# Layer-0 sampling positions as bytes through DRAM, paired query tiles, and context sums on TensorE

## The edit

Only the first two units of the first batch keep the spreading matmuls. Positions of the others are written as int8 to a DRAM tensor, and come back by 36 transfers, each of which spreads rows of 2 x 512 bytes over the partitions of one head. A head takes 80 rows instead of 79. Tiles 0 to 2 get steps of -1, 0, 1 by ScalarE's Sign, tiles 3 and 4 steps of 0 or 1 by a comparison on VectorE, 1,024 bytes at a time. Values and score products go by two query tiles at once. The product of values and weights writes 2 x NK terms, and all eight context tiles are summed on TensorE. On GpSimd the positions of batch 1 come ahead of its tables. The selection tile loaded at the start has 20 slices instead of 50.

```diff
-RH = KNOTS + 1
+RH = KNOTS + 2
+SYM = (0, 1, 2)
+SPREAD = 2
...
+FETCH = ((0, 2, 5), (1, 0, 2), (1, 2, 5))
+SELS = SPREAD * ZT
+RUNS = [(t, h, max(0, h * RH - t * P), min(P, h * RH + RH - t * P)) for t, (h0, h1) in enumerate(TH) for h in range(h0, h1)]
...
+        places_out = nc.dram_tensor("places", (B, HK, S), I8, kind="Internal").ap()
...
+        ORDER = ((0, 0), (3, 0), (0, 1), (3, 1), (1, 0), (4, 0), (1, 1), (4, 1), (2, 0), (2, 1))
+        LATE_FETCH = (1,)
...
+        def weigh_values(engine, b, q, s):
+            vals = smp[:, b, q, :, :].rearrange("p k (h s d) -> p k s h d", h=H, s=2)[:, :, s, :, :]
+            share = wab[:, q, :, :].rearrange("p (k h) s -> p k s h", k=NK)[:, :, s, :].unsqueeze(3).broadcast_to([P, NK, H, HD])
+            to = terms[:, QT * b + q, :, :].rearrange("p (k s) (h d) -> p k s h d", s=2, h=H)[:, :, s, :, :]
+            return engine.tensor_tensor(to, vals, share, ALU.mult)
...
         def score_product(n):
-            (b, k), q = UNITS[n // QT], n % QT
-            query = qs[:, QT * b + q, :].rearrange("p (h d) -> p h d", h=H).unsqueeze(2).broadcast_to([P, H, 2, HD])
-            return nc.vector.tensor_tensor(sampled(prod[:, n % 4, :]), sampled(bank(4 + q))[:, :, :, 0:HD], query, ALU.mult)
+            (b, k), q = UNITS[n // 2], n % 2 * 2
+            keys = ps[:, 4 + q:6 + q, :].rearrange("p q (n d) -> p q n d", d=2 * HD)[:, :, :, 0:HD]
+            query = query_pairs(b)[:, q:q + 2, :].rearrange("p q (n d) -> p q n d", d=HD)
+            to = prod[:, n % 2 * 2:n % 2 * 2 + 2, :].rearrange("p q (n d) -> p q n d", d=HD)
+            return nc.vector.tensor_tensor(to, keys, query, ALU.mult)
...
+            def store_positions(b):
+                sp.wait_ge(t8_sb, b + 1)
+                sp.dma_start(places_out[b], t8[:, b, :]).then_inc(pos_stored, 16)
+                sp.wait_ge(pos_stored, 16 * (b + 1))
+            def fetch(i):
+                b, k0, k1 = FETCH[i]
+                s0 = NK * b + k0 - SPREAD
+                for t, h, r0, r1 in RUNS:
+                    c = 2 * NK * h
+                    src = places_out[b, c + 2 * k0:c + 2 * k1, :].rearrange("(k o) q -> k (o q)", o=2)
+                    sp.dma_start(raw[r0:r1, s0:s0 + k1 - k0, t, :], src.partition_broadcast(r1 - r0)).then_inc(spread_in[i], 16)
+            store_positions(0)
+            fetch(0)
+            store_positions(1)
+            fetch(1)
+            fetch(2)
...
+            def context_sum_T(t):
+                b, q = t // QT, t % QT
+                for i in range(2 * NK):
+                    ins = mm(ps[:, b, q * P:q * P + P], terms[:, t, i, :], ident,
+                             start=(q == 0 and i == 0), stop=(i == 2 * NK - 1), skip_group_check=True)
+                return ins
...
-                    if u + 1 < len(UNITS):
+                    if u + 1 < SPREAD:
                         for i in range(cuts[q], cuts[q + 1]):
                             spread(u + 1, i)
...
+            for q in range(QT):
+                pe.wait_ge(val_done, q + 1)
+                ins = context_sum_T(q)
+            ins.then_inc(cT_ps, 1)
+            keep_warm(3, identb[:], warm, 1)
             project0(0)
+            pe.wait_ge(val_done, QT + 1)
+            context_sum_T(4)
+            keep_warm(5, identb[:], warm)
+            pe.wait_ge(val_done, QT + 2)
+            context_sum_T(5).then_inc(cT_ps, 1)
+            keep_warm(4, identb[:], warm)
             project0(1)
             pe.wait_ge(wab_done, 3)
+            keep_warm(6, identb[:], warm)
+            for n, t in enumerate((7, 6)):
+                pe.wait_ge(val_dve, n + 1)
+                ins = context_sum_T(t)
...
+            def step_pair(u, t):
+                dve.wait_ge(spread_in[fetch_of(u)], 16 * len(RUNS))
+                dve.wait_ge(smp_ps, 4 * (u - 1))
+                x = steps[:, u % 2, t, :, :].rearrange("p o q -> p (o q)")
+                v.tensor_scalar(x, raw[:, u - SPREAD, t, :], f1("edge")[:, t:t + 1], 0.0, ALU.add, ALU.is_gt).then_inc(step_dve, 1)
...
-            def value_sum(b, q):
-                src = smp[:, b, q, :, :].rearrange("p k (h s d) -> p h d k s", h=H, s=2)[:, :, HD:2 * HD, :, :]
-                return v.tensor_reduce(cr[:, QT * b + q, :].rearrange("p (h d) -> p h d", h=H), src, AX.XY, ALU.add)
...
+            for q in (3, 2):
+                for side in range(2):
+                    ins = weigh_values(v, 1, q, side)
+                ins.then_inc(val_dve, 1)
...
+            def step_pair(u, t):
+                act.wait_ge(spread_in[fetch_of(u)], 16 * len(RUNS))
+                act.wait_ge(smp_ps, 4 * (u - 1))
+                x = steps[:, u % 2, t, :, :].rearrange("p o q -> p (o q)")
+                s.activation(x, raw[:, u - SPREAD, t, :], ACT.Sign, bias=f1("edge")[:, t:t + 1]).then_inc(step_act, 1)
```

More of the change, by code:

```diff
@@ L15 @@
 I32 = mybir.dt.int32
+I8 = mybir.dt.int8
 ALU = mybir.AluOpType
@@ L67 @@
 AT2, N2 = places(LATER)
-SELS = NK * ZT
+FETCH = ((0, 2, 5), (1, 0, 2), (1, 2, 5))
+SELS = SPREAD * ZT
+UNITS = [(b, k) for b in range(B) for k in range(NK)]
+RUNS = [(t, h, max(0, h * RH - t * P), min(P, h * RH + RH - t * P)) for t, (h0, h1) in enumerate(TH) for h in range(h0, h1)]
 def build(nc, x_in, mask_in, pack1_in, pack2_in, coef_in, sel_in, wsel_in, identb_in, w1_in, w2_in, out):
@@ L146, in build @@
         ident = f1("ident")
-        smp = work[:, :].rearrange("p (b q k n) -> p b q k n", b=B, q=QT, k=NK)
+        smp = work[:, 0:B * QT * NK * 256].rearrange("p (b q k n) -> p b q k n", b=B, q=QT, k=NK)
+        terms = work[:, 10240:20480].rearrange("p (j i n) -> p j i n", j=NT, i=2 * NK)
+        raw = work[:, 10240:20480].bitcast(I8).rearrange("p (s t n) -> p s t n", s=len(UNITS) - SPREAD, t=TO)
         ffn = work[:, 0:4 * FJ * T].rearrange("p (a n) -> p a n", a=4)
@@ L151, in build @@
         w1 = work[:, 16384:20480].rearrange("p (e f) -> p e f", f=FF)
-        tv, ta, tb = (work[:, 16384 + i * NT * HK:16384 + (i + 1) * NT * HK].rearrange("p (t n) -> p t n", n=HK)
+        tv, ta, tb = (work[:, 8192 + i * NT * HK:8192 + (i + 1) * NT * HK].rearrange("p (t n) -> p t n", n=HK)
                       for i in range(3))
@@ L199, in build @@
         prod_done, scored = sem("prod_done"), sem("scored")
-        wab_done, val_done, term_done = sem("wab_done"), sem("val_done"), sem("term_done")
-        ctx_done, cT_ps, cT_sb, o_ps = sem("ctx_done"), sem("cT_ps"), sem("cT_sb"), sem("o_ps")
+        wab_done, val_done, val_dve = sem("wab_done"), sem("val_done"), sem("val_dve")
+        cT_ps, cT_sb, o_ps = sem("cT_ps"), sem("cT_sb"), sem("o_ps")
+        pos_stored, t8_sb = sem("pos_stored"), sem("t8_sb")
+        spread_in = [sem(f"spread_in{i}") for i in range(len(FETCH))]
         wqs_done, wdq_done, wT_ps, wT_sb = sem("wqs_done"), sem("wdq_done"), sem("wT_ps"), sem("wT_sb")
@@ L239, in build, with unit_steps, fetch_of, by_head @@
         GROUPS = (range(0, 4), range(4, 6), range(6, 8))
-        UNITS = [(b, k) for b in range(B) for k in range(NK)]
         def dve_makes(n):
-            return n % ZT in DVE_Z.get(n // ZT, DVE_USUAL)
-        def steps_of(n, mine):
-            return sum(dve_makes(i) == mine for i in range(n))
+            return ORDER[n % ZT][0] not in SYM
+        def unit_steps(u, mine):
+            whole = sum(dve_makes(i) == mine for i in range(ZT)) * min(u + 1, SPREAD)
+            return whole + max(0, u + 1 - SPREAD) * sum((t not in SYM) == mine for t in range(TO))
+        def fetch_of(u):
+            b, k = UNITS[u]
+            return [i for i, (b_, k0, k1) in enumerate(FETCH) if b_ == b and k0 <= k < k1][0]
+        def by_head(x):
+            return x.rearrange("p t (c h) -> p t c h", h=HO)
+        def head_first(x):
+            return x.rearrange("p t (h c) -> p t c h", h=HO)
+        def weigh_values(engine, b, q, s):
[3 more added lines that the diff above has]
+            return engine.tensor_tensor(to, vals, share, ALU.mult)
         def chunks(a, k0, k1):
@@ L379, in _ @@
             pe.wait_ge(id_in, 16)
-            pe.wait_ge(qr_sb, 2)
+            pe.wait_ge(qr_sb, 4)
             positions_T(0, 2)
@@ L389, in spread @@
                 n = u * ZT + i
+                t, o = ORDER[i]
                 if n >= 4:
                     mine = dve_makes(n - 4)
[L392 to L400, removed]
+                    pe.wait_ge(step_dve if mine else step_act, sum(dve_makes(j) == mine for j in range(n - 3)))
+                mm(bank(n % 4), sel[0:HK + 1, k * ZT + 2 * t + o, :], tT[:], start=True, stop=True).then_inc(z_ps, 1)
+            def context_sum_T(t):
[4 more added lines that the diff above has]
+                return ins
             def project0(n):
@@ L415, in _ @@
                 for q in range(QT):
-                    if u + 1 < len(UNITS):
+                    if u + 1 < SPREAD:
                         for i in range(cuts[q], cuts[q + 1]):
                             spread(u + 1, i)
[L419 to L424, removed]
```

(173 more changed lines are left out.)

78 lines of the change are left out of this document (22 added, 56 removed).

## The computation

```python
B, S, D = 2, 512, 128; M = 77; H, HD, NK = 16, 8, 5
Qp = q @ Wq.T + bq; K = k @ Wk.T + bk; V = v @ Wv.T + bv
off = (Qp @ Woff.T + boff).reshape(B, S, H, NK).transpose(0, 2, 1, 3)
loc_x = jnp.mod(ref + off + loc, sign_lens)
ix = ((loc_x / (M - 1) * 2.0 - 1.0 + 1.0) * M - 1.0) / 2.0
x0 = jnp.floor(ix); dx = ix - x0
i0 = x0.astype(jnp.int32); i1 = i0 + 1
sk = 0.5 * ((1 - dx) * gather_pad0(Kh, i0) + dx * gather_pad0(Kh, i1))
sv = 0.5 * ((1 - dx) * gather_pad0(Vh, i0) + dx * gather_pad0(Vh, i1))
attn = softmax(einsum('bhqd,bhqkd->bhqk', Qh / sqrt(HD), sk))
ctx = einsum('bhqk,bhqkd->bhqd', attn, sv)
x = x + ctx.reshape(B, S, D) @ Wo.T + bo
```

## The kernel as it stood

| | us |
|---|---|
| median of 3 runs (350.45 to 357.15) | 353.02 |
| profiled execution, its time | 350.27 |
| profiled execution, its span | 348.5 |
| busy: TensorE / VectorE / ScalarE / GpSimd | 299.1 / 267.9 / 196.5 / 123.1 |
| first to last sampling matmul (L437), from the span's start | 30.5 to 99.1 |
| last addition of the layer's attention to the residual (L926) | 123.8 to 124.5 |

### Its profile

How to read it: one execution, slowest core, us unless ns; L and a number is a source line. 1 busy time by engine, 2 the same in 40 slices (tenths; PEclk the granted TensorE clock), 3 DMA queues, 4 the chain that set the end, 5 groups by cost and what they waited for, 6 DMA issues and landing times.

```text
span 348.5 us, 6344 instructions
## 1 busy us (share of the span) xinstructions
PE 299.1 (86%) x2470; PEld 213.5 (61%) x2476; DVE 267.9 (77%) x561; ACT 196.5 (56%) x364; POOL 123.1 (35%) x102
## 2 busy tenths in 40 slices
PE   8788999899655978954888999788999998899993
PEld 7564877678543843421646848547767776577772
DVE  3693887979799876989757988677889989865561
ACT  1258788799310016845115946728577894765750
POOL 2039808382007910000020643301256633425343
PEclk9998999999895999999999999999999999999999
DMA  7800000000000290000000000000000000010000
GB/s 219 327 2 1 4 3 4 2 2 3 2 3 0 86 399 0 0 2 1 0 0 0 2 0 2 1 3 0 0 2 0 0 0 3 1 32 0 0 0 30
DMA packets 3365, 9.87 MB, mean 28 GB/s; under 512 B 315, under 2 KB 2491, under 8 KB 2824
## 3 DMA queue, kind: packets, MB, share of 16 engines
q1 hardware_dynamic: 3336, 9.48, 7.3%
HBM read 8.95 MB, written 0.52 MB: 27 GB/s over the span
## 4 chain that ended last, share of the span: by engine, by line
DVE 39%; PE 34%; issue 11%; ACT 7%; POOL 5%; DMA 2%; POOLq 0%; SPq 0%; ACTq 0%; DVEq 0%
PE ps L437 8%; DVE hidl L1171 4%; PE ps L393 4%; PE ps L546 3%; DVE gmx L976 3%; PE ps L557 3%; DVE xn L887 3%; POOL hidl L1559 3%; POOL yT L1580 2%; DMA maski<-in_mask_row 2%; PE ps L570 2%; PE ps L311 2%; DVE qab L853 2%; PE ps L447 2%; DVE prod L269 2%
## 5 line engine op out<-in xcount | busy, mean ns | idle before, releaser
L1401 ACT ACTIVATE steps<-ps,p 128x512 f32<-128x512 f32 x64 | 44.0, 696 | 19.8 <-PE ps L652 13.7
L437 PEld LDWEIGHTS ps<-tabs,steps 128*128 128x128 bf16 x1200 | 48.2, 100 | 8.8 <-issue 1.2
L1171 DVE TENSOR_TENSOR hidl<-steps,hidh 128x512 fp32r<-128x512 f32 x48 | 38.7, 828 | 17.4 <-ACT hidh L1229 16.7
L1229 ACT COPY work<-ps 128x256 f32<-128x256 f32 (+2 forms) x78 | 36.3, 485 | 23.6 <-PE ps L437 10.4
L437 PE MATMUL ps<-tabs,steps 128*128 128x64 bf16 (+1 forms) x1200 | 49.4, 202 | 0.0
L1274 ACT ACTIVATE steps<-ps 128x512 bf16<-128x512 f32 x81 | 44.5, 624 | 3.8 <-PE ps L393 3.6
L1559 POOL TENSOR_TENSOR hidl<-steps,hidh 128x512 fp32r<-128x512 f32 x16 | 20.6, 1290 | 62.3 <-DVE hidh L1165 62.3
L311 PE MATMUL ps<-wsel,identb 128*128 128x512 bf16 x117 | 29.6, 390 | 11.3 <-DVE gmx L976 7.1
L393 PE MATMUL ps<-tT,sel 81*128 81x512 bf16 x100 | 30.3, 392 | 7.0 <-DVE steps L793 2.9
L1452 POOL TENSOR_TENSOR rstd<-var,mhalf 128x4 f32<-128x4 f32 x8 | 8.1, 1016 | 65.0 <-DVE var L755 64.9
L1229 ACT COPY xT<-ps 128x512 f32<-128x512 f32 (+1 forms) x11 | 6.0, 545 | 41.4 <-PE ps L305 27.8
(11 more groups left out here) (226 smaller groups left out, 624.0 us busy)
## 6 DMA issues: line engine op xcount, KB each, us to landing
work<-in_w SPq DMA_DIRECT2D x2, 2048.0 KB, 9.8
sel<-in_sel SPq DMA_DIRECT2D x1, 1600.0 KB, 10.9
p<-in_pack SPq DMA_DIRECT2D x1, 1184.0 KB, 13.3
p<-in_pack SPq DMA_DIRECT2D x1, 599.5 KB, 5.1
xr<-in_x_rows SPq DMA_DIRECT2D x1, 512.0 KB, 4.1
out<-qs SPq DMA_DIRECT2D x2, 256.0 KB, 3.1
coef<-in_coef SPq DMA_DIRECT2D x1, 385.0 KB
wsel<-in_wsel SPq DMA_DIRECT2D x1, 256.0 KB, 13.5
```

What stands on the lines that cost most here:

```text
L437: ins = mm(ps[:, 4 + q, (o * HO + h0) * 32:(o * HO + h1) * 32], steps[:, u % 2, i, q * P:q * P + P], tabs[:, b, part, at * 32:(at + h1 - h ...
L1171: v.tensor_tensor(hidl[:, n % 2, j, :], hid[:, j, :], hidh[:, n % 2, j, :].bitcast(F32), ALU.subtract).then_inc(hid_l, 1)
L1229: s.copy(dst, src).then_inc(done, 1)
L1401: s.activation(hid[:, j, :], bank(3 + m % 4 if m % 4 < 3 else 0), ACT.Gelu, bias=f2("b1")[:, e * EJ + j:e * EJ + j + 1]).then_inc(h_sb, 1)
```

## Timing with the edit

Change in run time: +2.3%.

The changed kernel takes 360.05 us (median of 4 runs, 358.41 to 361.48) against 352.41 us (median of 4, 350.45 to 357.15). The ratio is 1.0226, with a 95% interval of 1.0197 to 1.0256: it is slower, by about 2.3%. The profiled execution has a span of 358.9 us, 10.4 us longer than before.

A forecast was written before the change was run, and what follows sets the result against it. VectorE was to bound layer 0's sampling stage, 53 us of work plus 3 us of stalls replacing 68 us. With an earlier start and no tail gain, about 12 us of 353 go: 341 us, range 333 to 351.

The forecast's parts named there:

- TensorE falls to 4.2 us a unit: Layer 0's sampling stage: eight of ten units lose about 2.1 us of spreading matmuls, leaving 4.2 of 6.3 us on TensorE.
- VectorE bounds the stage, 53 us of work and 3 us of stalls: Layer 0's sampling stage: VectorE, some 5.0 us a unit, becomes the bound; 53 plus 3 us replace 68, saving 11 to 12.
- the 1.1 us assumed: VectorE in the sampling stage: each of two threshold passes a unit was put at about 1.1 us.
- ScalarE at 4.1 us a unit: Sampling stage: three ScalarE passes of about 1.0 us and two copies of about 0.57 us make 4.1 us a unit.
- The other side: Sampling stage: batches wait 8 to 10 us for bytes, GpSimd slows VectorE's SBUF passes; about 361 us; slower given 0.09.
- No gain in the tail: Behind the sampling stage: longer TensorE context sums and removed VectorE sums were taken to balance, for no gain.
- the forecast of 9 to 11: TensorE's forty-term sums of batch 0: four query tiles take 9 to 11 us, beside the last softmax.
- The stage starts 1 us earlier: Start of layer 0's sampling stage: shorter position arithmetic brings it forward by about 1 us.

## Looking back

### Why the prediction was wrong

Forecast were 341 us, in a range of 333 to 351; measured were 360.05 us.

A unit below is one batch and sampled position, 120 sampling matmuls on TensorE; the stage is the ten units, from the first to the last sampling matmul, 68.6 us before and 77.2 after.

The main cause: the pairing makes VectorE's score product wait for two query tiles and their copy, and the step passes that TensorE needs for its next unit stand behind that product in VectorE's queue (and, once, behind the end of the softmax). VectorE waited 23.5 us for such copies. TensorE's idle time in the stage rose from 4.5 to 24.9 us. With only these passes put ahead of the product, the kernel took 347.16 us; with the pairing alone undone it took 347.12 us. Either edit takes back 13 us, more than the whole loss of 7.6.

Step by step:

- *TensorE falls to 4.2 us a unit.* Nearly: 4.30 us at full clock. But that was no longer what a unit lasts.
- *VectorE bounds the stage, 53 us of work and 3 us of stalls.* This is the step that failed, and in it the term for the stalls. The work came out as summed: VectorE was busy for 52.7 of the stage's 77.2 us. (Two errors offset each other in that: a threshold pass over 1,024 bytes took 0.74 us while GpSimd was idle, not the 1.1 us assumed, and up to 2.56 us beside it.) The stalls were 24.5 us and not 3; they had been set without following the order of the queues. Uncontended, a unit starts, its first two tiles take 2.15 us, the copy 0.58, product and sum 1.4, the pass 0.74: the next unit can start 5.2 us after this one (66.16 to 71.38), though each engine has less than that to do. In the first units and at the softmax the same order cost gaps of 2.5, 2.8, 3.1 and 6.7 us. Of the last, 2.8 us lie with ScalarE, whose passes stood behind the softmax's exponent.
- *ScalarE at 4.1 us a unit.* Three passes of 1.15 us and two copies of 0.58 make 4.6 us, and it did not bound the stage either.
- *Not in the sum at all: the clock.* With the gaps TensorE's granted clock was 0.73 instead of 0.93 between 25 and 50 us; units of 4.30 us took up to 5.87. By an estimate from such units, about 5 us.
- *The other side, named as late bytes and slow passes, about 361 us.* The time is nearly hit by luck, as the main mechanism is another. The first 1.9 MB of bytes came at 36 us, about 10 us after their first transfer was issued, for a first use at 42.5; no engine waited for them. GpSimd's slowing is real: passes of 0.74 us took 1.55 to 2.56 us beside its multiplications and the rounding of weights behind them, and with GpSimd quiet for the last four units these took 3.4 us less. It is a share of the loss and not the main cause, as the gaps of the first units and at the softmax stayed.
- *No gain in the tail.* Nearly: it took 26.6 us from the last sampling matmul to the residual, against 25.4. The forty sums of batch 0 took 9.2 us beside the last softmax, inside the forecast of 9 to 11, but the working was off: the 5.7 us for two query tiles before were called a time at the low clock, while the granted clock there was 0.81. At 1.00, four tiles took 9.2 us.
- *The stage starts 1 us earlier.* It started 0.3 us earlier. The position bytes' own cast of 0.62 us went onto ScalarE ahead of the first Sign passes.

Even with the order mended the kernel takes 347 us and not 341. Its sixteen threshold passes are then busy for 20.8 us, against 11.7 us with the change's own order and GpSimd quiet in the second half, and ScalarE waits 1.39 us for bytes. How many of the 6 us these explain was not tried.

The Trainium skill, page "SBUF — State Buffer", section "SBUF: two separate sides", says that VectorE in a two-port mode and GpSimd hold their shared port pair for a whole instruction, and that the other one is blocked meanwhile. The trace agrees with such a blocking: GpSimd's instructions there last 1.15 to 2.13 us each, and VectorE's passes beside them grew from 0.74 to as much as 2.56 us. That the passes ran in a two-port mode no run here shows. The change of source exposed them: the old passes over PSUM took at most 0.69 us, with GpSimd busy or not. It is not SBUF alone, as the sums of the score products also read SBUF and took 0.69 us beside GpSimd too.

### What to carry to other kernels

When a change joins small operations into larger ones, look at what stands behind them in each queue, and who waits for that; sum the chain from one unit's start to the next's, and not only each engine's work. Put the operations that feed the critical engine ahead of those that wait for it, softmax and scores included. If busy times of all engines fall and the time rises, print the critical engine's timeline with its gaps, and next to it the queue of the engine that ends each gap.

### What the runs showed of the hardware

- A VectorE comparison from 1,024 int8 elements in SBUF to bf16 took 0.74 us, hardly more than 0.69 us for 512 f32 elements from PSUM; ScalarE's Sign over the same 1,024 bytes took 1.15 us.
- Thirty-six transfers of 1 KB rows, 32 to 240 KB each, landed 2.4 to 5.4 us after issue. Issuing twelve kept the queue for 6.25 us.
- A wait for several semaphores is easily put down to the wrong one: the gap of 2.58 us ahead of the unit at 96.58 stands under ScalarE, whose last pass for that unit, started at 92.46 and 1.15 us long, had ended 3.0 us before, while VectorE's slowed pass, 93.92 to 96.48, ended 0.1 us before the restart.
